# Spreading three bias rows with fp32 products on TensorE, adding epsilon on GpSimd, and a new order of every engine's work, in a graph transformer layer on eight cores

## Chip, cores and metric

The kernel runs on the 8 cores of one Trainium2 chip. Each core has 8 of the 64 graphs and a copy of all weights; the cores don't talk to each other. The metric is the device time of the slowest core, in microseconds (us).

## What is computed

For each graph of 128 nodes with 256 features the reference does one layer of masked attention and a two-layer perceptron:

```
nx  = layernorm(x, ln1_g, ln1_b)
q, k, v = nx @ Wq + bq, nx @ Wk + bk, nx @ Wv + bv        # 8 heads of 32
attn = softmax(where(adj, q k^T / sqrt(32), -1e9))
x   = x + (attn v) @ Wo + bo
nx  = layernorm(x, ln2_g, ln2_b)
out = x + gelu(nx @ W1 + b1) @ W2 + b2                    # 256 -> 1024 -> 256
```

`bv`, `bo` and `b2` are vectors of 256 values that are added along the features of rows whose partitions are nodes. They are therefore needed as rows that stand alike in all 128 partitions. The layer norm divides by the root of variance + 1e-5.

## The kernel before, in words

The 8 graphs of a core are worked in 4 pairs. A pair passes these stages: statistics and normalisation of x (`pair_stats`, `variances`, `inv_std`, `pair_norm`), transposes, a split of the normalised values into an upper and a lower fp32r half (`upper_half`, `lower_half`), the products for keys, queries and values (three fp32r products for one fp32 product), scores, a row minimum with the mask added (`scores_out`), exponentials (`exps`), normalisation by the reciprocal sums (`reciprocals`, `normalise`), transposes of the weights (`weights_transposed`, `weights_out`), weighted values, output projection, residual (`add_out_bias`, `residual`), the second norm (`stats_2`, `variances_2`, `inv_std2`, `norm_2`, `split_2`), and the perceptron (`up`, `up_out`, `gelu`, `split_h`, `down`, `add_mlp_bias`, `outputs`). The perceptron's weights are split too, in 8 parts (`mlp_upper` on VectorE, `mlp_lower` on GpSimd).

There is no scheduler at run time. Each engine's program is a list of calls written out by hand, one engine after another (GpSimd from line 340, ScalarE from 479, VectorE from 719, TensorE from 1055), and the engines meet by semaphores. An engine works its list strictly in order, so a call that waits holds back all behind it.

Places that the change touches:

- Loads stand in SyncE's queue, lines 244 to 260. The three bias rows are loaded as 128 copies each, with `partition_broadcast(P)`: `bv_rows` (line 251) ahead of pair 2 of x (`load_pair(2)`), `bo_rows` (254) ahead of the first perceptron weight, `b2_rows` (260) last. Their readers are `values_out` on VectorE (line 622), `add_out_bias` (315) and `add_mlp_bias` (336) on GpSimd.
- `variances` and `variances_2` on VectorE end in an addition of epsilon to two variances per partition (lines 580 and 676). GpSimd's `inv_std` and `inv_std2` (283, 329) then raise the sum to the power -0.5.
- The head of TensorE's list: warm-up products of the identity with itself (line 873), `transposed(0)`, the keys' and queries' products of pair 0 (lines 896 and 902), two more warm-ups, then `scores(0)`, with `transposed(1)` between its halves.
- VectorE's list puts `pair_stats(2)` and `variances(2)` ahead of `scores_out(0, 0)`:

```
            first_query_out(1)
            pair_stats(2)
            variances(2)
            scores_out(0, 0)
            upper_half(1)
```

Of the kernel before, what the change touches and what calls it, by code (L numbers as in the profile page):

```python
# [10 lines left out]
P = 128  # L11
# [5 lines left out]
def build_gnn_layer(nc, x, adj, columns, wq, wk, wv, bv, wo, bo, w1, w2, b2, out):  # L17
# [26 lines left out]
    with ctx:  # L44
# [30 lines left out]
        minus_half = sb("minus_half", [P, 2])  # L75

# [91 lines left out]
        bo_in = sem("bo_in")  # L168
        bv_in = sem("bv_in")
        b2_in = sem("b2_in")  # L170
# [63 lines left out]
        def _(sp):  # L234
# [10 lines left out]
            sp.dma_start(cols[:, :], columns).then_inc(cols_in, 16)  # L245
            load_wide(qkv_raw[:, Q, :, :], wq, qkv_in[Q])
# [13 lines left out]
            sp.dma_start(b2_rows[:, :], b2.partition_broadcast(P)).then_inc(b2_in, 16)  # L260
# [12 lines left out]
        def _(pool):  # L273
            nc.gpsimd.memset(ident[:, :], 0.0).then_inc(id_zero, 1)
            pool.wait_ge(id_zero, 1)
# [3 lines left out]
            nc.gpsimd.memset(minus_half[:, :], -0.5).then_inc(consts, 1)  # L279

            def inv_std(i):
# [30 lines left out]
            def add_out_bias(i):  # L312
                pool.wait_ge(bo_in, 16)
# [12 lines left out]
            def inv_std2(i):  # L326
                pool.wait_ge(var2_done, i + 1)
                gs = slice(2 * i, 2 * i + 2)
# [3 lines left out]
            def add_mlp_bias(i):  # L332
                pool.wait_ge(b2_in, 16)
# [6 lines left out]
            pool.wait_ge(consts, 2)  # L340
# [12 lines left out]
            normalise(0, 1)  # L353
            lower_half(2)
            normalise(1, 0)
            mlp_lower(0)
            normalise(1, 1)
            inv_std(3)
            normalise(2, 0)
            add_out_bias(1)  # L360
            normalise(2, 1)
            normalise(3, 0)
            lower_half(3)
# [837 lines left out]
```

## Time and profile before

| quantity | value |
|---|---|
| time, median of 3 runs (lowest to highest) | 107.68 us (107.46 to 107.81) |
| the profiled execution's own time | 108.15 us |
| its span on the slowest core, core 3 | 106.4 us |
| spans of the eight cores | 104.5 to 106.4 us |
| busy share: TensorE, VectorE, ScalarE, GpSimd | 92%, 72%, 70%, 48% |
| granted TensorE clock, all cores | 0.997 to 1.000 |

The profile is of one execution. Its times run from the span's start on the core that is looked at. PE is TensorE, DVE is VectorE, ACT is ScalarE, POOL is GpSimd, SP is SyncE, and a "q" behind the name is the engine's instruction queue, where loads are issued. L622 is line 622 of the kernel. A line of a timeline reads: start, duration, engine, line, operation, output<-input, count, and in brackets how long the engine was idle before and what ended that. Matmuls overlap in their pipeline, so one that is shown with 0.28 us lets the next start after less. An fp32 product that is neither a transpose nor fp32r shows as two records.

### The profile page before, as it was taken

The numbers are of one execution on the slowest core, as the hardware profiler recorded it, in microseconds if no ns is written. First come the engines' busy times: TensorE is split into PE (matmuls) and PEld (weight loads), VectorE is DVE, ScalarE is ACT, GpSimd is POOL, SyncE is SP. The second block draws the span as 40 slices with busy tenths as digits, with TensorE's granted clock in tenths as the row PEclk, the third lists the DMA queues.
The fourth block names the chain that finished last, engine by engine and source line by source line (L and its number), as shares of the span: only waits on it lengthen the run. The fifth ranks groups of instructions, "written<-read, shape, count | busy, mean of one in ns | idle before, by whom it ended". The sixth has DMA issues, their size and how long they took to land.

```text
span 106.4 us, 2777 instructions; the slowest of 8 cores (104.5 to 106.4 us)
## 1 busy us (share of the span) xinstructions
PE 98.1 (92%) x938; PEld 91.9 (86%) x938; DVE 77.1 (72%) x295; ACT 74.4 (70%) x241; POOL 51.2 (48%) x56
## 2 busy tenths in 40 slices
PE   4978996998969999998999999999999999999990
PEld 4956985986859899887989998999999999999990
DVE  0469769799797998999998788696937865301831
ACT  3238049998999979889219996587599994506900
POOL 2024857749978795977966596743600000000000
PEclk9999999999999999999999999999999999999998
DMA  2975999930000000000000000000000203000022
GB/s 46 267 203 76 243 228 246 359 116 5 0 6 0 0 6 3 0 0 0 0 6 3 3 0 6 0 0 3 6 0 0 99 0 105 0 0 0 2 103 99
DMA packets 5486, 5.96 MB, mean 56 GB/s; under 512 B 608, under 2 KB 5216, under 8 KB 5472
## 3 DMA queue, kind: packets, MB, share of 16 engines
q1 hardware_dynamic: 5056, 5.39, 18.6%
q10 hardware_dynamic: 416, 0.39, 1.3%
q8 instruction: 8, 0.13, 0.5%
q14 instruction: 6, 0.05, 0.1%
HBM read 4.73 MB, written 1.05 MB: 54 GB/s over the span
## 4 chain that ended last, share of the span: by engine, by line
PE 72%; DVE 9%; DMA 9%; SPq 3%; issue 3%; POOL 1%; DVEq 0%; POOLq 0%
PE bank L1048 21%; PE bank L1029 20%; DMA xs<-in_x 9%; PE bank L964 7%; PE bank L987 5%; PE bank L868 4%; PE bank L977 4%; PE bank L896 4%; DVE pw L634 3%; PE bank L902 2%; PE bank L950 2%; DVE pT L648 2%; PE bank L1001 2%; DVE stats L573 1%; POOL nt_lo L291 1%
## 5 line engine op out<-in xcount | busy, mean ns | idle before, releaser
L439 ACT ACTIVATE pw<-pw,min_z 128x128 f32<-128x128 f32 x64 | 24.8, 392 | 1.8 <-DVE min_z L634 1.8
L709 DVE TENSOR_TENSOR h_lo<-h_sb,h_hi 128x256 fp32r<-128x256 f32 x32 | 14.4, 458 | 12.4 <-ACT h_sb L476 12.3
L308 POOL TENSOR_TENSOR pw<-pw,rinv 128x512 f32<-128x512 f32 x16 | 16.8, 1058 | 7.0 <-DVE rinv L642 7.0
L1029 PE MATMUL bank<-n_hi,mlp_hi 128*128 128x256 f32 x64 | 18.9, 295 | 0.0
L1048 PE MATMUL bank<-mlp_hi,h_hi 128*128 128x256 f32 x64 | 18.2, 284 | 0.0
L1029 PE MATMUL bank<-n_lo,mlp_hi 128*128 128x256 f32 x64 | 18.0, 281 | 0.0
L1029 PE MATMUL bank<-n_hi,mlp_lo 128*128 128x256 f32 x64 | 18.0, 281 | 0.0
L1048 PE MATMUL bank<-mlp_lo,h_hi 128*128 128x256 f32 x64 | 17.9, 280 | 0.0
L1048 PE MATMUL bank<-mlp_hi,h_lo 128*128 128x256 f32 x64 | 17.9, 279 | 0.0
L634 DVE CUSTOM_DVE_ANT_0 pw<-bank,mask_add 128x128 f32<-128x128 f32 x64 | 14.3, 282 | 0.0
L472 ACT ACTIVATE h_hi<-bank,cols 128x256 fp32r<-128x256 f32 x16 | 8.0, 498 | 6.3 <-PE bank L1029 6.3
L1029 PEld LDWEIGHTS bank<-n_hi,mlp_hi 128*128 128x128 f32 x64 | 12.1, 188 | 0.3 <-issue 0.2
L439 ACT ACTIVATION_READ_ACCUMULATOR pw<-pw,min_z 128x1 f32 x64 | 12.2, 190 | 0.0
L1029 PEld LDWEIGHTS bank<-n_hi,mlp_lo 128*128 128x128 f32 x64 | 12.1, 189 | 0.0
L1048 PEld LDWEIGHTS bank<-mlp_lo,h_hi 128*128 128x128 f32 x64 | 12.0, 188 | 0.0
L1048 PEld LDWEIGHTS bank<-mlp_hi,h_hi 128*128 128x128 f32 x64 | 12.0, 188 | 0.0
L1029 PEld LDWEIGHTS bank<-n_lo,mlp_hi 128*128 128x128 f32 x64 | 12.1, 188 | 0.0
L1048 PEld LDWEIGHTS bank<-mlp_hi,h_lo 128*128 128x128 f32 x64 | 12.0, 188 | 0.0
L322 POOL TENSOR_TENSOR mlp_lo<-mlp_raw,mlp_hi 128x512 fp32r<-128x512 f32 x8 | 10.5, 1320 | 2.3 <-DVE mlp_hi L664 2.3
L964 PE MATMUL bank<-ident,pw 128*128 128x128 f32 x64 | 9.9, 278 | 1.0 <-DVE pT L648 0.9
L896 PE MATMUL bank<-nt_hi,wqkv_hi 128*128 128x256 f32 x32 | 8.9, 304 | 1.6 <-ACT nt_hi L415 0.7
L964 PEld LDWEIGHTS bank<-ident,pw 128*128 128x128 f32 x64 | 7.0, 140 | 2.3 <-issue 1.5
(80 smaller groups left out, 234.2 us busy)
## 6 DMA issues: line engine op xcount, KB each, us to landing
mlp_raw<-in_w SPq DMA_DIRECT2D x2, 1024.0 KB, 13.9
xs<-in_x SPq DMA_DIRECT2D x3, 256.0 KB, 9.7
out<-xs SPq DMA_DIRECT2D x3, 256.0 KB, 2.2
qkv_raw<-in_wk ACTq DMA_DIRECT2D x1, 256.0 KB, 4.0
qkv_raw<-in_wq SPq DMA_DIRECT2D x1, 256.0 KB, 5.2
qkv_raw<-in_wv SPq DMA_DIRECT2D x1, 256.0 KB, 6.4
wo_sb<-in_wo SPq DMA_DIRECT2D x1, 256.0 KB, 11.1
out<-xs SPq DMA_DIRECT2D x2, 128.0 KB, 1.7
```

What stands on the lines that cost most here:

```text
L308: nc.gpsimd.tensor_tensor(pw[:, u, hs, :], pw[:, u, hs, :], rinv[:, u, hs].unsqueeze(2).to_broadcast([P, HPT, S]), ALU.mult).then_inc(p_do ...
L322: nc.gpsimd.tensor_tensor(mlp_lo[:, n, part], mlp_raw[:, n, part], mlp_hi[:, n, part].bitcast(FP32), ALU.subtract)\
L439: nc.scalar.activation(pw[:, u, h, :], pw[:, u, h, :], ACT.Exp, bias=min_z[:, u, h:h + 1], scale=-1.0, accum_out=sums[:, u, h:h + 1]).then ...
L472: nc.scalar.activation(h_hi[:, n % HB, :], sums_of, ACT.Gelu, bias=b1_cols[:, f:f + 1]).then_inc(h_hi_done, 1)
L634: nc.vector.tensor_tensor_reduce(out=pw[:, u, h, :], in0=s_ps[j][:, g % 2, k, :], in1=mask_add[:, g, :], scale=-SCALE, scalar=3e38, op0=AL ...
L709: nc.vector.tensor_tensor(h_lo[:, n % HB, :], h_sb[:, n % 2, :], h_hi[:, n % HB, :].bitcast(FP32), ALU.subtract).then_inc(h_lo_done, 1)
L868: mm = nc.tensor.matmul(dst, a(k), b(k), start=(n == 0), stop=(n == len(terms) - 1))
L896: nc.tensor.matmul(dst, w[:, n, k, m * P:(m + 1) * P], nt_hi[:, i % 2, k, :], start=(k == 0 and w is wqkv_hi), stop=False)
L964: mm = nc.tensor.transpose(pt_ps[:, h, :], pw[:, g % NB, HPT * k + h, :], ident[:, :])
L987: mm = nc.tensor.matmul(wo_ps[:, b, :], oT[:, b, k, :], wo_sb[:, k, :], start=(k == 0), stop=(k == KT - 1))
L1029: mm = nc.tensor.matmul(up_ps(i, f), a[:, k, outs], b[:, i % 2, k, :], start=(n == 0), stop=(n == len(terms) - 1))
L1048: mm = nc.tensor.matmul(y_ps(i, j), a[:, n % HB, toks], b[:, f, :], start=(f == 0 and u == 0), stop=(f == FT - 1 and u == 2))
```

## The change

Three things change together.

1. The three bias vectors are loaded into one partition, by three loads right behind the one of `columns`, ahead of the queries' weight. TensorE multiplies a column of 128 ones with them (one product of 512 columns for `bv` and `bo`, one of 256 for `b2`), and ScalarE copies the two results from PSUM into `bias_rows`. This stands between `transposed(0)` and the first keys' product. The two warm-ups that stood ahead of `scores(0)` now stand behind these products. `scores(0)` waits until the copies are done, as it writes the same banks.
2. The addition of epsilon goes from VectorE to GpSimd, in front of each power.
3. The four compute engines' lists get a new order.

```diff
@@ sb tensors
-        bv_rows = sb("bv_rows", [P, H])
-        bo_rows = sb("bo_rows", [P, H])
-        b2_rows = sb("b2_rows", [P, H])
+        bias_one = sb("bias_one", [1, 3, H])
+        ones_one = sb("ones_one", [1, P])
+        bias_rows = sb("bias_rows", [P, 3, H])
+        bv_rows, bo_rows, b2_rows = (bias_rows[:, n, :] for n in range(3))
@@ sync
             sp.dma_start(cols[:, :], columns).then_inc(cols_in, 16)
+            for n, row in enumerate((bv, bo, b2)):
+                sp.dma_start(bias_one[:, n, :], row.partition_broadcast(1)).then_inc(bias_in, 16)
             load_wide(qkv_raw[:, Q, :, :], wq, qkv_in[Q])
...
-            sp.dma_start(bv_rows[:, :], bv.partition_broadcast(P)).then_inc(bv_in, 16)
             load_pair(2)
             load_wide(wo_sb[:, :, :], wo, wo_in)
-            sp.dma_start(bo_rows[:, :], bo.partition_broadcast(P)).then_inc(bo_in, 16)
...
-            sp.dma_start(b2_rows[:, :], b2.partition_broadcast(P)).then_inc(b2_in, 16)
@@ gpsimd
             def inv_std(i):
+                pool.wait_ge(mv_done, 2 * i + 2)
+                nc.gpsimd.tensor_tensor(var_eps[:, 2 * i:2 * i + 2], mv[:, 2 * i:2 * i + 2, 1],
+                                        eps[:, :], ALU.add).then_inc(var_done, 1)
                 pool.wait_ge(var_done, i + 1)
...
             inv_std(1)
+            weights_lo(V, slice(0, 2))
             masks(1)
-            masks(2)
-            masks(3)
-            weights_lo(V, slice(0, 2))
-            inv_std(2)
             lower_half(1)
             add_out_bias(0)
+            inv_std(2)
             normalise(0, 0)
+            masks(2)
...
             normalise(4, 1)
-            mlp_lower(1)
-            mlp_lower(2)
-            mlp_lower(3)
+            masks(3)
+            add_out_bias(1)
             normalise(5, 0)
             normalise(5, 1)
+            add_out_bias(2)
+            add_mlp_bias(0)
+            inv_std2(1)
             normalise(6, 0)
@@ scalar
+            def bias_rows_out(n):
+                act.wait_ge(rows_mm, n + 1)
+                if n == 0:
+                    nc.scalar.activation(bias_rows[:, 0:2, :], halves_of(2), ACT.Copy).then_inc(rows_done, 1)
+                else:
+                    nc.scalar.activation(bias_rows[:, 2, :], bank[3][:, 0:H], ACT.Copy).then_inc(rows_done, 1)
...
             weights_hi(K)
             first_upper()
+            weights_hi(Q)
+            bias_rows_out(0)
+            bias_rows_out(1)
             first_transposed_out()
-            weights_hi(Q)
+            keys_out(0, [0])
             weights_hi(V)
@@ vector
-                dve.wait_ge(mv_done, 2 * i + 2)
-                nc.vector.tensor_scalar(var_eps[:, 2 * i:2 * i + 2], mv[:, 2 * i:2 * i + 2, 1], EPS, None,
-                                        ALU.add).then_inc(var_done, 1)
...
             first_lower(0)
+            pair_stats(1)
+            variances(1)
             first_lower(1)
             weights_lo(Q, 0)
-            pair_stats(1)
-            variances(1)
+            pair_norm(1)
             first_query_out(0)
-            pair_norm(1)
             first_query_out(1)
+            upper_half(1)
+            scores_out(0, 0)
             pair_stats(2)
+            scores_out(0, 1)
             variances(2)
-            scores_out(0, 0)
-            upper_half(1)
-            scores_out(0, 1)
@@ tensor
+            def spread_biases():
+                pe.wait_ge(ones_done, 1)
+                pe.wait_ge(bias_in, 48)
+                nc.tensor.matmul(bank[2][:, :], ones_one[:, :], bias_one[:, 0:2, :], start=True, stop=True)\
+                    .then_inc(rows_mm, 1)
+                nc.tensor.matmul(bank[3][:, 0:H], ones_one[:, :], bias_one[:, 2, :], start=True, stop=True)\
+                    .then_inc(rows_mm, 1)
...
             transposed(0)
+            spread_biases()
+            warm_up(WARM[2])
             project_upper(K, k_ps(0, 0), 0, 0)
...
-            warm_up(WARM[2])
+            transposed(1)
             scores(0, [0])
-            transposed(1)
             scores(0, [1])
             values(0)
             second_keys()
             queries(1)
+            weights_transposed(0, 0)
             transposed(2)
             values(1)
-            weights_transposed(0, 0)
+            weights_transposed(0, 1)
             scores(1)
-            weights_transposed(0, 1)
```

Later in the lists, `mlp_upper` and `mlp_lower` of the perceptron's weights stand further apart (on VectorE, parts 3 to 7 come later), `weights_transposed` of several graphs stands ahead of the product that it followed, `out_projection(3)` comes behind the first `down`, and on VectorE `outputs` of a pair comes behind the `split_h` calls that it stood among (`outputs(2)` behind the very last one).

## Rows read from the trace of the kernel before

**Rows 1.** Cores: span, granted TensorE clock.

```profile
core 3: 106.4 us, clock 0.997
...
core 6: 104.5 us, clock 0.998
```

**Rows 2.** Timeline of DVE, first mask-and-minimum of the kernel, core 3, then core 6.

```profile
15.41 0.29 DVE L634 CUSTOM_DVE_ANT_0 pw<-bank,mask_add 128x128 f32<-128x128 f32 x1
...
13.87 0.29 DVE L634 CUSTOM_DVE_ANT_0 pw<-bank,mask_add 128x128 f32<-128x128 f32 x1
```

**Rows 3.** Windows of core 3: length, busy us of PE, PEld, DVE, ACT, POOL, clock, DMA.

```profile
15.00:50.00 35.00, 32.07 (x360) 28.94 (x360) 32.65 (x171) 32.12 (x134) 27.04 (x25) 1.00 0.21 61
...
50.00:103.00 53.00, 53.00 (x484) 51.77 (x482) 35.48 (x99) 36.14 (x97) 18.16 (x17) 1.00 0.05 17
```

**Rows 4.** The chain that ended last, core 3, around pair 2's load.

```profile
4.57 9.69 DMA xs<-in_x
...
14.28 0.75 DVE stats L573 x2
```

**Rows 5.** Loads and stores: issue to landing; issue of pair 1; landings of the pairs.

```profile
bv_rows<-in_bv SPq DMA_DIRECT2D x1, 128.0 KB, 8.4
...
out<-xs SPq DMA_DIRECT2D x3, 256.0 KB, 2.2
...
cols<-in_columns SPq DMA_DIRECT2D x1, 10.0 KB, 3.1
...
2.60 0.43 SPq L239 DMA_DIRECT2D xs<-in_x  x1
...
DMA to landing us min/median/max: 5.7/9.7/11.9
```

**Rows 6.** Windows of core 3 at the head, columns as in rows 3.

```profile
3.00:7.00 4.00, 3.84 (x19) 3.48 (x18) 1.88 (x8) 0.78 (x2) 0.71 (x1) 1.00 0.94 254
7.00:11.00 4.00, 2.99 (x21) 2.37 (x20) 3.79 (x13) 3.01 (x6) 1.46 (x3) 1.00 0.60 93
```

**Rows 7.** Timeline of core 3's head: transposes, first keys' product, second copy, last scores.

```profile
6.73 0.76 PE L886 MATMUL bank<-ident,nx 128*128 128x128 f32 x4 [0.16 <-DVE nx L589]
...
8.18 0.56 ACT L420 ACTIVATE nt_sb<-bank,cols 128x256 f32<-128x256 f32 x1
8.20 0.36 PE L896 MATMUL bank<-nt_hi,wqkv_hi 128*128 128x256 f32 x1 [0.70 <-ACT nt_hi L415]
...
13.71 0.73 PE L950 MATMUL bank<-k_sb,q_sb 32*128 32x128 f32 x16
```

**Rows 8.** Nearest to the new work: fp32 products (chain), warm-ups (timeline), PSUM copies (groups).

```profile
35.61 1.82 PE bank L987 x8
...
11.93 0.61 PE L873 MATMUL bank<-ident 128*128 128x128 f32 x4
...
L447 ACT ACTIVATE pT<-bank 128x512 f32<-128x512 f32 x8 | 4.7, 589 | 5.2 <-PE bank L964 4.7 <-PE bank L977 0.5
...
L426 ACT ACTIVATE k_sb<-bank,cols 128x256 f32<-128x256 f32 x8 | 3.3, 461 | 0.0
```

**Rows 9.** Timeline of core 3: small work of GpSimd.

```profile
5.52 0.71 POOL L283 TENSOR_TENSOR rstd<-var_eps,minus_half 128x2 f32<-128x2 f32 x1 [4.01 <-DVE var_eps L580]
...
10.44 0.40 POOL L302 TENSOR_SCALAR mask_add<-adj_u 128x256 f32<-128x256 uint8 x1
```

**Rows 10.** Single lines of VectorE: duration in ns, least, median, most.

```profile
L676 DVE TENSOR_SCALAR var_eps<-mv x4: 171/370/648, 39.3 to 73.3; 128x2 f32<-128x2 f32 x4
...
L695 DVE TENSOR_TENSOR n_lo<-n_sb,n_hi x4: 691/692/1647, 45.6 to 82.9; 128x512 fp32r<-128x512 f32 x4
```

**Rows 11.** Split of pair 1 (timeline) and the product behind it (chain), core 3.

```profile
58.35 0.69 DVE L695 TENSOR_TENSOR n_lo<-n_sb,n_hi 128x512 fp32r<-128x512 f32 x1
...
59.48 1.42 PE bank L1029 x12
```

**Rows 12.** The chain's last piece of work, core 3.

```profile
103.78 0.42 DVE xs L717
```

More of the change, by code:

```diff
@@ L167, in build_gnn_layer @@
         cols_in = sem("cols_in")
-        bo_in = sem("bo_in")
-        bv_in = sem("bv_in")
-        b2_in = sem("b2_in")
+        bias_in = sem("bias_in")
+        ones_done = sem("ones_done")
+        rows_mm = sem("rows_mm")
+        rows_done = sem("rows_done")
         wo_in = sem("wo_in")
@@ L344, in _ @@
             inv_std(1)
+            weights_lo(V, slice(0, 2))
             masks(1)
-            masks(2)
-            masks(3)
-            weights_lo(V, slice(0, 2))
-            inv_std(2)
             lower_half(1)
             add_out_bias(0)
+            inv_std(2)
             normalise(0, 0)
+            masks(2)
             normalise(0, 1)
+            normalise(1, 0)
             lower_half(2)
-            normalise(1, 0)
-            mlp_lower(0)
             normalise(1, 1)
             inv_std(3)
+            mlp_lower(0)
             normalise(2, 0)
-            add_out_bias(1)
+            mlp_lower(1)
             normalise(2, 1)
+            mlp_lower(2)
+            lower_half(3)
             normalise(3, 0)
-            lower_half(3)
-            add_out_bias(2)
             normalise(3, 1)
@@ L771, in _ @@
             scores_out(4, 1)
+            reciprocals(3, 1)
             residual(0)
@@ L776, in _ @@
             variances_2(0)
+            mlp_upper(3)
+            weights_out(3)
+            reciprocals(4, 1)
             scores_out(5, 0)
-            mlp_upper(6)
+            scores_out(5, 1)
             norm_2(0)
-            reciprocals(4, 1)
-            weights_out(3)
+            reciprocals(5, 0)
             values_out(3)
-            scores_out(5, 1)
+            scores_out(6, 0)
+            weights_out(4)
             split_2(0)
-            reciprocals(5, 0)
-            scores_out(6, 0)
-            scores_out(6, 1)
             reciprocals(5, 1)
-            weights_out(4)
-            reciprocals(6, 0)
             residual(1)
-            up_out(0, 0)
             stats_2(2)
@@ L795, in _ @@
             variances_2(1)
+            up_out(0, 0)
             weights_out(5)
+            scores_out(6, 1)
             up_out(0, 1)
+            reciprocals(6, 0)
             up_out(0, 2)
@@ L817, in _ @@
             up_out(1, 2)
+            weights_out(7)
             up_out(1, 3)
@@ L821, in _ @@
             split_h(0, 2)
+            mlp_upper(6)
             mlp_upper(7)
-            split_h(0, 3)
             residual(3)
             stats_2(6)
+            stats_2(7)
+            variances_2(3)
+            split_h(0, 3)
             split_h(0, 4)
             split_h(0, 5)
-            stats_2(7)
-            variances_2(3)
             norm_2(3)
@@ L837, in _ @@
             split_h(1, 4)
-            outputs(0)
             split_h(1, 5)
             split_h(1, 6)
+            split_h(1, 7)
+            outputs(0)
+            split_h(2, 0)
             split_2(3)
-            split_h(1, 7)
-            split_h(2, 0)
             split_h(2, 1)
+            outputs(1)
             split_h(2, 2)
@@ L848, in _ @@
             split_h(2, 5)
-            outputs(1)
             split_h(2, 6)
@@ L856, in _ @@
             split_h(3, 4)
-            outputs(2)
             split_h(3, 5)
@@ L860, in _ @@
             split_h(3, 7)
+            outputs(2)
             outputs(3)
@@ L942, in scores @@
                     pe.wait_ge(z_done, 2 * HEADS * i)
+                else:
+                    pe.wait_ge(rows_done, 2)
                 for k in ks:
@@ L1074, in _ @@
             queries(1)
+            weights_transposed(0, 0)
             transposed(2)
             values(1)
-            weights_transposed(0, 0)
+            weights_transposed(0, 1)
             scores(1)
-            weights_transposed(0, 1)
+            weights_transposed(1, 0)
             keys(2)
-            weights_transposed(1, 0)
+            weights_transposed(1, 1)
             queries(2)
-            weights_transposed(1, 1)
             weighted_values(0)
@@ L1099, in _ @@
             scores(3)
+            transposed_2(0)
             weights_transposed(4, 1)
             out_projection(1)
+            weights_transposed(5, 0)
             up(0, 0)
-            weights_transposed(5, 0)
+            weights_transposed(5, 1)
             up(0, 1)
-            weights_transposed(5, 1)
             up(0, 2)
```

112 lines of the change are left out of this document (54 added, 58 removed).

## The prediction

> **What bounds it now.** The time is that of the slowest core, so the list of cores comes first. Core 3 needs 106.4 us, core 6 with the same program 104.5 [rows 1]. The reason is seen at the first mask-and-minimum on VectorE: it starts at 15.41 us on core 3 and at 13.87 on core 6 [rows 2]. A start that is 1.54 later ends 1.9 later, so each us at this point costs the end one us or a little more (1.9 / 1.54 = 1.2). Why core 3 is late stands in its chain of waits: the load of pair 2 of x is issued at 4.57 and lands 9.69 later, at 14.26, and VectorE then does that pair's statistics from 14.28 [rows 4]. They stand ahead of the first `scores_out` in its list, while the last scores of pair 0 were ready at 13.71 + 0.73 = 14.44 [rows 7]. So about 1 us of core 3 is a load that came late, not work.
>
> Next the stages by windows. From 50 to 103 us TensorE is busy 53.00 of 53.00: that stage shifts as a whole, with whatever comes before it. From 15 to 50 it is busy 32.07 of 35.00, VectorE 32.65, ScalarE 32.12, GpSimd 27.04 [rows 3]. Nothing is idle for long there, and TensorE's 2.93 us of idle are all that a better order can win.
>
> **The loads.** `bv` in 128 copies stands right ahead of pair 2. It lands 8.4 us after its issue [rows 5], and between 7 and 11 us, where it is under way, the core moves 93 GB/s, against 254 between 3 and 7 [rows 6]. At the good rate its 128 KB would need 0.5 us; at 93 GB/s they need 1.4. Removing it brings pair 2 forward by 0.5 to 1.4 us. Against that stand three issues of 0.43 us, 0.47 with the gap, ahead of the queries' weight, pair 1 and the rest, less one removed ahead of pair 2: 0.9 later at worst for pair 2, 1.4 for pair 1, and nothing where the engines are full anyway (share 0.94 from 3 to 7 [rows 6]). Pair 1 was issued at 2.60 and landed 5.7 later, at 8.3 [rows 5]; I take 8.8, between 8.3 and 9.7. For pair 2 I take about 13. It hardly matters any more, since `pair_stats(2)` now comes behind the first `scores_out`. The other two broadcasts, 256 KB, fall late among loads that one weight split waits for; I count nothing for them.
>
> **The head of TensorE.** The new products wait for the third row's load. It takes pair 1's place, the fifth issue, at 2.60. The small load ahead of it, `columns`, took 3.1 [rows 5], which gives 5.7, ahead of the need at 7.5; with pair 1's 5.7 it would be 8.3, and everything behind on TensorE 0.8 later. I take no wait. The transposes end at 6.73 + 0.76 = 7.5, and the first keys' product starts at 8.20, when ScalarE has its operand [rows 7]. The nearest rows to the new products are the output projection's, fp32 with 128 rows: four of 256 columns (8 records) in 1.82, so 0.455 each. 768 columns cost 3 x 0.455 = 1.37. The two warm-ups take 0.5 (four records in 0.61, of which the last 0.1 overlaps what follows) [rows 8]. Keys then start at 7.5 + 1.37 + 0.5 = 9.4, 1.2 later. The lower bound of the products is nothing beyond the 0.7 of idle that stands there; the upper is twice the price, 2.7, as no row shows a product with one row of weights. I take 1.37, from rows of the same type. By the Trainium skill (TensorE: Matmul & The Clock Gate, Part 2) the number of rows makes no difference to a load of weights, and the sum would be the same.
>
> ScalarE's two copies (0.59 and 0.46 [rows 8]) stand ahead of its copy of the second transposed half, with the queries' weight. That copy, at 8.18 before [rows 7], comes at about 9.7; VectorE's lower half follows, and the second part of the keys' product ends near 11.1, some 1.4 later. The queries' product, which used to wait for GpSimd, now follows at once and ends at 12.5 (1.4 for twelve products of this shape [rows 11]). The warm-ups ahead of the scores are gone; the transposes of pair 1 and two halves of scores show as 0.76 and twice 0.73 [rows 7], and as each overlaps the next by some 0.2, they take 1.6. Last scores: 14.1, against 14.44. So the head costs TensorE 1.2 and gives it back. VectorE has split pair 1 by then and starts the first mask-and-minimum at 14.3, against 15.41: **minus 1.1** on core 3. On a core like 6 the same steps give 13.4 to 13.9 against 13.87, so about nothing: the gain is in the slow cores.
>
> **Epsilon.** VectorE loses eight additions of 0.17 to 0.65, at the median of four of them, 0.37, about 3 in all [rows 10]. GpSimd gains eight. An addition costs more than nothing and no more than the power of the same shape, 0.71; a pass over 256 elements takes 0.40 [rows 9]. I take 0.3, near the last, so 2.4 for the eight, of which five (1.5) lie from 15 to 50. GpSimd has 8 us to spare there [rows 3], so this is off the path; where a norm waits, it costs 0.1 to 0.3 and saves VectorE as much. Behind the wait for the variances now stand `normalise` and the masks. I count zero; the ends are minus 1 and plus 1.5.
>
> Here a rule is to be weighed. The same addition takes 0.17 once and 0.65 another time, and the lower split of a pair 0.69 or 1.65, where GpSimd was working [rows 10]. The Trainium skill (SBUF — State Buffer, Who interferes with whom) says that the port pair that VectorE shares with GpSimd is an exclusive lock, so that one blocks fully. By that rule the additions leave a queue where they were blocked, and GpSimd, now fuller, blocks others more often. That is the rival on the slow side.
>
> **The new order.** Pair 1 is split before the first scores are read, and GpSimd's lower half of it runs ahead of the keys' second product, which before left TensorE idle. `weights_transposed` stands ahead of long products. Of the 2.93 idle I take 0.4, with bounds of plus 1 (new waits) and minus 2.9. It is little because VectorE and ScalarE are over 91% busy there. At the tail `outputs(2)` moves behind the last split: its store lands within 2.2 us [rows 5], issued about 2 us ahead of the last sum at 103.78 [rows 12]. Nothing.
>
> **Sum.** 1.1 to 1.2 from the start of the scores and 0.4 from the order: 1.6. The profiled execution is 106.4 by span and 108.15 by its own time, so 104.8 and 106.55. The median of the runs is 107.68, 0.47 below that execution; I take the difference over: 106.1.
>
> **Rivals.**
> - *All idle goes.* Last scores 0.3 earlier on TensorE and none of the 2.93 idle left: 3.2 less, 104.5. For it: the idle pieces are single waits for one engine. Against it: three engines are over 91% busy. In part, 2 us or more, it has a chance of 0.17.
> - *The head eats it.* Pair 1 lands at 9.7, or the new products cost twice: scores are read at 15.2 or later, and the order wins nothing. 107.5. For it: every step of the head waits for the one before. Against it: the first half has 0.7 of idle to fill. 0.2, over half of it within the bound of no change.
> - *VectorE blocked by GpSimd*, slower. Place: `split_2` of pairs 1 and 2. The lower part costs 1.65 instead of 0.69 when blocked [rows 10], and the cast ahead of it as much again, so 1.9 a pair. After the split of pair 1 at 59.04 the product behind it starts at 59.48 [rows 11], so 0.44 is hidden and 1.5 goes to TensorE. Both pairs: 3.0 more, 107.68 - 1.6 + 3.0 = 109.1. It decides from 1.9 us of such blocking. For it: the first pair's split was blocked in the old order, and biases and masks are now packed around it. Against it: GpSimd often waits for `reciprocals` at those times. 0.15.
> - The forecast itself, 105.4 to 106.9: 0.48.
>
> About 0.3% (0.32 us) is what a measurement of this kernel can tell from no change: below 107.36 is faster, above 108.0 slower. Faster 0.73, the same 0.11, slower 0.16. The range takes in the forecast, most of the larger gain and the eaten one, 104.7 to 107.9.
>
> **What would show it.** Right: the slowest core's first mask-and-minimum starts near 14.3; two new PE groups of 0.9 and 0.45 us; keys start near 9.4; spans closer together than 1.9 us; no wait of VectorE for pair 2. Wrong: a later start than 15.2, PE idle over 2.9 from 15 to 50, or idle at all after 50; then the order, or GpSimd's locks (long casts), took it back.

## The result, and the profile after

The changed kernel takes 106.78 us (median of 4 runs, 106.55 to 106.82), the one before 107.75 beside it (4 runs, 107.46 to 107.82). The ratio is 0.9901 with a 95% interval of 0.988 to 0.9922: **1.07 us faster**, where 1.6 were forecast. It lies inside the range given, 0.7 above the forecast; most of the gain came from another step than the one that was to bring it. Some executions are slow, over 1.5% above the kernel's fastest or, in five runs of the experiment e5 and one of f1, with two to four cores at 0.83 to 0.88 of the clock: medians and ratios leave all of these out, and the counts of cores further down leave out those six.

| quantity | before | after |
|---|---|---|
| profiled execution's own time | 108.15 | 106.55 |
| its span, slowest core | 106.4 (core 3) | 104.8 (core 5) |
| spans of the eight cores | 104.5 to 106.4 | 103.5 to 104.8 |
| busy share: TensorE, VectorE, ScalarE, GpSimd | 92, 72, 70, 48% | 95, 73, 71, 51% |
| cores with a granted clock of about 0.984 | none | two |

The list of cores after (span, granted TensorE clock), the two last and one other:

```profile
core 2: 104.7 us, clock 0.983
core 3: 104.0 us, clock 1.000
core 5: 104.8 us, clock 0.984
```

The two last cores, 2 and 5, are the two with the lower clock. Next, VectorE's timeline after, first mask-and-minimum on cores 5 and 3, which answers to [rows 2]:

```profile
15.35 0.28 DVE L650 CUSTOM_DVE_ANT_0 pw<-bank,mask_add 128x128 f32<-128x128 f32 x1
...
14.57 0.28 DVE L650 CUSTOM_DVE_ANT_0 pw<-bank,mask_add 128x128 f32<-128x128 f32 x1
```

15.35 stands where 14.3 was forecast, and it is later than the 15.2 that the prediction named as its sign of being wrong. Against 15.41 of core 3 before, the head gave 0.06 us on the core that sets the time. Core 3, at full clock, has 14.57. The other late one is core 2 with 15.31; the remaining five lie at 13.64 to 14.59.

Why cores 5 and 2 are late is seen in the head of TensorE. Timeline of core 5 after:

```profile
6.28 0.76 PE L906 MATMUL bank<-ident,nx 128*128 128x128 f32 x4 [0.47 <-DVE nx L605]
6.97 1.12 PE L890 MATMUL bank<-bias_one,ones_one 1*128 1x512 f32 x2
...
8.58 1.22 PE L885 MATMUL bank<-ident 128*128 128x128 f32 x4
9.45 0.56 PE L916 MATMUL bank<-nt_hi,wqkv_hi 128*128 128x256 f32 x1
9.81 0.41 PE L916 MATMUL bank<-nt_hi,wqkv_lo 128*128 128x256 f32 x1
10.03 0.41 PE L916 MATMUL bank<-nt_hi,wqkv_hi 128*128 128x256 f32 x1
...
13.92 1.17 PE L972 MATMUL bank<-k_sb,q_sb 32*128 32x128 f32 x32
```

And the same places on core 3:

```profile
7.24 1.12 PE L890 MATMUL bank<-bias_one,ones_one 1*128 1x512 f32 x2
...
8.72 0.71 PE L885 MATMUL bank<-ident 128*128 128x128 f32 x4
9.19 0.36 PE L916 MATMUL bank<-nt_hi,wqkv_hi 128*128 128x256 f32 x1
9.40 0.28 PE L916 MATMUL bank<-nt_hi,wqkv_lo 128*128 128x256 f32 x1
9.51 0.28 PE L916 MATMUL bank<-nt_hi,wqkv_hi 128*128 128x256 f32 x1
...
13.15 1.17 PE L972 MATMUL bank<-k_sb,q_sb 32*128 32x128 f32 x32
```

Core 5 begins its spread products 0.27 earlier than core 3 (6.97 against 7.24) and its scores 0.77 later (13.92 against 13.15). Between them the warm-ups take 1.22 instead of 0.71, and the keys' products follow each other by 0.21 to 0.22 instead of 0.12. Windows of core 5 after at those places (length, busy us of PE, PEld, DVE, ACT, POOL, then the granted clock, DMA share and GB/s):

```profile
7.00:8.00 1.00, 1.00 (x4) 0.51 (x4) 1.00 (x3) 0.57 (x1) 0.00 (x0) 1.00 0.82 257
8.00:9.00 1.00, 1.00 (x5) 0.55 (x4) 0.76 (x3) 0.97 (x2) 0.26 (x1) 0.64 1.10 265
9.00:10.00 1.00, 1.00 (x6) 1.00 (x6) 0.91 (x5) 0.88 (x3) 0.88 (x2) 0.50 0.94 251
...
11.00:12.00 1.00, 1.00 (x8) 1.00 (x7) 0.73 (x2) 0.08 (x1) 0.23 (x1) 0.66 0.98 260
```

The granted clock falls to 0.50, 1.2 of 2.4 GHz, from about 8.3 us on, and is back before 12. What TensorE did just before is the one-row products, from 6.97 on, and from 7 us on it shows as busy 1.00 of 1.00. But ahead of the transposes at 6.28 it had waited 0.47 us for VectorE, and on core 2 it was idle for 0.12 at the same place. Core 1 waited longer there and kept its clock (timeline of core 1 after):

```profile
6.47 0.76 PE L906 MATMUL bank<-ident,nx 128*128 128x128 f32 x4 [0.89 <-DVE nx L605]
```

On the six cores other than 5 and 2 the clock stays at 1.00. The Trainium skill (TensorE: Matmul & The Clock Gate, Part 1) says that a clock gate follows how busy the array has been of late; here it closed about 2 us behind a wait of 0.47, in a stretch that the record calls wholly busy.

The bigger stages of core 5 after, answering to [rows 3, 6], and its loads (issue to landing):

```profile
7.00:11.00 4.00, 4.00 (x16) 3.06 (x16) 3.34 (x10) 2.41 (x5) 2.02 (x4) 0.66 0.92 259
15.00:50.00 35.00, 34.22 (x387) 31.84 (x384) 33.23 (x169) 31.95 (x134) 30.14 (x32) 1.00 0.09 30
```

```profile
mlp_raw<-in_w SPq DMA_DIRECT2D x2, 1024.0 KB, 10.3
xs<-in_x SPq DMA_DIRECT2D x3, 256.0 KB, 6.6
...
cols<-in_columns SPq DMA_DIRECT2D x1, 10.0 KB, 2.6
```

Between 7 and 11 us core 5 moves 259 GB/s where core 3 before moved 93, the pairs land after a median of 6.6 us instead of 9.7, and the perceptron's weights after 10.3 instead of 13.9. That is slowest core against slowest core. Before, only cores 3 and 5 were so slow there (93 and 113 GB/s); the other six moved 215 to 298 with the same 128-copy loads, and core 6 had its pairs after 6.7. After, all eight move 244 to 269. So the broadcasts don't slow every core; without them none is slow. From 15 to 50 TensorE is idle 0.78 us instead of 2.93. Its timeline has one wait of note left there; before, core 6 had four, of 0.35, 0.37, 0.98 and 0.69. After, core 5, with the scores of pair 2 behind it:

```profile
20.17 0.66 PE L986 MATMUL bank<-ident,pw 128*128 128x128 f32 x4 [0.57 <-POOL pw L315]
...
31.98 1.17 PE L972 MATMUL bank<-k_sb,q_sb 32*128 32x128 f32 x32
```

These scores start 31.98 - 15.35 = 16.63 after the first mask-and-minimum. On core 3 before it was 18.32, on core 6 17.84. From that first mask to TensorE's last product it is 86.8 us after (on cores 5 and 6 alike), against 88.3 on core 3 and 88.0 on core 6 before. So the stretch behind the head is 1.2 to 1.5 us shorter, and the head on the slowest core equal.

GpSimd's additions (groups, core 5 after: busy us, mean ns, idle before) cost what was taken for them, 0.3:

```profile
L336 POOL TENSOR_TENSOR var_eps<-mv,eps 128x2 f32<-128x2 f32 x4 | 1.3, 313 | 0.0
L287 POOL TENSOR_TENSOR var_eps<-mv,eps 128x2 f32<-128x2 f32 x4 | 1.1, 279 | 3.3 <-DVE mv L597 3.3
```

### The profile page after: what moved, and what is told of

Read it like the earlier page. It is cut to its first block, busy times and chain, and to the rows that moved or that the text cites. A ratio compares the mean times of both kernels' runs of the same rounds, so it can differ in the third digit from the quotient of the medians.

```text
span 104.8 us, 2790 instructions; the slowest of 8 cores (103.5 to 104.8 us)
## 1 busy us (share of the span) xinstructions
PE 99.2 (95%) x942; PEld 93.7 (89%) x942; DVE 76.3 (73%) x287; ACT 74.7 (71%) x243; POOL 53.4 (51%) x66
## 4 chain that ended last, share of the span: by engine, by line
PE 75%; POOL 10%; ACT 4%; DMA 3%; DVE 2%; issue 2%; POOLq 0%; DVEq 0%
PE bank L1070 22%; PE bank L1051 22%; PE bank L1009 7%; PE bank L986 6%; PE bank L916 4%; POOL pw L315 3%; PE bank L880 3%; DMA xs<-in_x 3%; POOL nt_lo L298 2%; PE bank L972 2%; POOL rstd L290 2%; PE bank L999 2%; PE bank L1023 2%; ACT nt_sb L425 2%; PE bank L922 2%
## 5 line engine op out<-in xcount | busy, mean ns | idle before, releaser
L721 DVE TENSOR_TENSOR h_lo<-h_sb,h_hi 128x256 fp32r<-128x256 f32 x32 | 15.1, 479 | 12.9 <-ACT h_sb L493 12.9
L916 PE MATMUL bank<-nt_hi,wqkv_hi 128*128 128x256 f32 x32 | 9.5, 318 | 0.0
L493 ACT ACTIVATE h_sb<-bank,cols 128x256 f32<-128x256 f32 x16 | 7.8, 485 | 1.7 <-DVE h_lo L721 1.7
## 6 DMA issues: line engine op xcount, KB each, us to landing
mlp_raw<-in_w SPq DMA_DIRECT2D x2, 1024.0 KB, 10.3
```

What stands on the lines that cost most here:

```text
L493: nc.scalar.activation(h_sb[:, n % 2, :], sums_of, ACT.Gelu, bias=b1_cols[:, f:f + 1]).then_inc(gelu_done, 1)
L721: nc.vector.tensor_tensor(h_lo[:, n % HB, :], h_sb[:, n % 2, :], h_hi[:, n % HB, :].bitcast(FP32), ALU.subtract).then_inc(h_lo_done, 1)
L916: nc.tensor.matmul(dst, w[:, n, k, m * P:(m + 1) * P], nt_hi[:, i % 2, k, :], start=(k == 0 and w is wqkv_hi), stop=False)
```

## The experiments

Three questions were open. Does the clock's fall come from the products with one row, and what does it cost? What do the loads give by themselves? Is the long stage's gain the order's, or epsilon's? The table has all runs; "low cores" counts, over all runs of a kernel, the cores whose mean granted clock is below 0.99, mostly 0.98, which is what the dip in the head leaves.

| kernel | spread | order | epsilon | median us | ratio to before (95%) | low cores |
|---|---|---|---|---|---|---|
| changed | 1 row | new | GpSimd | 106.78 | 0.9901 (0.988 to 0.9922) | 10 of 32 |
| f4_changed_again | 1 row | new | GpSimd | 106.58 | 0.9865 (0.982 to 0.9909) | 14 of 48 |
| e7_warm_first | 1 row, warm-ups first | new | GpSimd | 106.32 | 0.9879 (0.9819 to 0.9938) | 4 of 48 |
| e5_spread_alone | 1 row | old | VectorE | 108.21 | 1.0026 (0.9988 to 1.0063) | 10 of 56 |
| e1_old_loads | none, 128 copies | new | GpSimd | 106.66 | 0.991 (0.9873 to 0.9946) | 6 of 88 |
| e4_bv_behind | none, `bv` later | old | VectorE | 107.47 | 0.9982 (0.9952 to 1.0011) | 4 of 96 |
| e3_rows97 | 97 rows | new | GpSimd | 106.07 | 0.984 (0.9807 to 0.9872) | 0 of 40 |
| h2_rows97_again | 97 rows | new | GpSimd | 106.10 | 0.9823 (0.9781 to 0.9865) | 0 of 48 |
| f5_rows97_no_warm | 97 rows, no warm-ups | new | GpSimd | 106.23 | 0.9844 (0.9792 to 0.9896) | 0 of 48 |
| f1_rows97_eps_dve | 97 rows | new | VectorE | 107.36 | 0.9948 (0.9926 to 0.997) | 0 of 88 |
| f2_rows97_alone | 97 rows | old | VectorE | 106.84 | 0.9908 (0.9874 to 0.9941) | 0 of 48 |
| g1_old_order_eps_pool | 97 rows | old | GpSimd | 108.23 | 1.0011 (0.9981 to 1.0041) | 0 of 96 |
| h1_no_eps | 97 rows | new | left out | 106.62 | 0.9878 (0.9833 to 0.9922) | 0 of 48 |

The kernel before had medians of 107.71 (beside e1 to e5), 107.89 (beside e7, f1, f2, f4) and 108.14 (beside f5, g1, h1, h2), with 29 low cores among 504, 17 of them in the last of these sets, where its median is highest. The 97-row kernel repeats within 0.03 us (106.07, 106.10), so medians of kernels are compared directly too.

### The clock

**e3_rows97.** The same products and the same sums, with the weights in 97 rows instead of one: 96 rows of zeros, which VectorE writes in 0.70 us while it would wait for x, and the bias in row 96. TensorE waits for the zeros as well.

```diff
-        bias_one = sb("bias_one", [1, 3, H])
-        ones_one = sb("ones_one", [1, P])
+        bias_one = sb("bias_one", [97, 3, H])
+        ones_one = sb("ones_one", [97, P])
...
-                sp.dma_start(bias_one[:, n, :], row.partition_broadcast(1)).then_inc(bias_in, 16)
+                sp.dma_start(bias_one[96:97, n, :], row.partition_broadcast(1)).then_inc(bias_in, 16)
...
+            nc.vector.memset(bias_one[0:96, :, :], 0.0).then_inc(zeros_done, 1)
```

> The changed kernel with the same products over 97 rows in place of one: rows 0 to 95 are zeros, set by VectorE at the start, row 96 holds the biases. The products' times are the same. Theory (products of one row leave TensorE's clock to fall on some cores, to 1.2 GHz between 8 and 11.5 us): with 97 rows fewer cores, or none, fall; no core has a mean granted clock of 0.98, the slowest span is 104.6 or less, and the time is 106.1 to 106.5. Rival (the clock falls because of the pauses and transposes ahead of them, or of the zeros, whatever the rows): 2 to 4 cores of each run still show 0.98 and the time stays at 106.5 to 106.9.

Measured: 106.07 us, and no core below 0.99 in any run. Core 5's spread and warm-ups in e3 (timeline):

```profile
7.16 1.02 PE L894 MATMUL bank<-bias_one,ones_one 97*128 97x512 f32 x2
...
8.46 0.61 PE L888 MATMUL bank<-ident 128*128 128x128 f32 x4
```

One of its windows (columns as above):

```profile
9.00:10.00 1.00, 1.00 (x10) 0.93 (x8) 1.00 (x3) 0.62 (x2) 0.67 (x2) 1.00 0.81 247
```

The spread takes 1.30 us with 97 rows (7.16 to 8.46), where with one row it took 1.48 on a core at full clock (core 3 after, 7.24 to 8.72), and the clock stays at 1.00. First masks: 13.66 to 14.69 on the eight cores, so the 15.3 are gone. The time falls by 0.5 to 0.7 us against the changed kernel, a little below the 106.1 to 106.5 that the theory expected.

The profiles also answer whether the wait ahead of the transposes is the cause by itself. Three profiled executions have one-row products right behind the transposes (changed, f4, e5). Of their 24 cores nine were idle for 0.12 us or more between 4.5 and 7 us, and four of these nine fell (0.46, 0.12, 0.50 and 0.18 of idle); of the 15 without such idle time none did. The seven profiled executions with 97 rows have 20 cores with such idle time, up to 0.61, and none fell. So in these traces it took both, a wait and one-row products behind it. How long the wait was does not decide: cores with 0.86 and 0.89 kept their clock.

**e5_spread_alone.** The kernel before, its lists untouched, with the loads and the one-row products of the change.

```diff
-            sp.dma_start(bv_rows[:, :], bv.partition_broadcast(P)).then_inc(bv_in, 16)
...
+            for n, row in enumerate((bv, bo, b2)):
+                sp.dma_start(bias_one[:, n, :], row.partition_broadcast(1)).then_inc(bias_in, 16)
...
             transposed(0)
+            spread_biases()
...
             weights_hi(Q)
+            bias_rows_out(0)
+            bias_rows_out(1)
```

> The kernel before with only the bias rows spread by products with ones (one-partition loads behind that of the columns, products behind the first transposes, ScalarE's copies behind that of the queries' weight); orders and epsilon as before. Theory: the head alone gains little or nothing, since the products cost 1 us ahead of the keys and pair 2's statistics are no longer late: first mask-and-minimum at 14.5 to 15.5 on the slowest core, against 15.41, 91 us from there to the end, time 107.2 to 107.9. Rival (the loads are the gain): time 106.9 or less.

Measured: 108.21, no faster than before, and above what either side expected. Of the seven runs that count, six have one to three low cores and take 108.16 to 108.36; the one without takes 106.82. Windows of core 4, the last one in the profiled run (span 106.5, first mask at 15.97, the others at 13.75 to 14.53):

```profile
8.00:9.00 1.00, 1.00 (x7) 0.67 (x6) 0.97 (x4) 1.00 (x3) 0.04 (x1) 1.00 1.05 263
9.00:10.00 1.00, 1.00 (x7) 1.00 (x6) 1.00 (x5) 1.00 (x3) 0.97 (x1) 0.50 1.04 309
10.00:11.00 1.00, 1.00 (x7) 1.00 (x6) 0.45 (x4) 0.48 (x2) 0.84 (x2) 0.50 0.92 251
```

The fall is there with the old lists too, in six of seven runs, so the products bring it and not the new order.

**f2_rows97_alone.** e5 with the 97-row edit of e3.

> The kernel before with only the bias rows spread, by products over 97 rows; orders and epsilon as before. Theory (the products with one row alone gained nothing because the clock fell; the loads as such gain a little, since no core waits for pair 2): no core at 0.98, time 106.7 to 107.2, slowest span about 105. Rival (the spread itself costs what it gains even at full clock): 107.4 to 108.0.

Measured: 106.84 (106.80 to 107.04), 0.9908, no low core. That is the value of e5's one run without a low core, 106.82. So with old lists the spread is worth about 1.0 us (0.9908 of 107.89), as the theory had it, and the one-row form loses all of it to the clock: a run with a low core takes 1.3 to 1.5 us more there.

**f4_changed_again** and **e7_warm_first**, side by side. f4 is the changed kernel; e7 puts the warm-ups, which multiply 128 rows, ahead of the spread instead of behind it:

```diff
-            spread_biases()
-            warm_up(WARM[2])
+            warm_up(WARM[2])
+            spread_biases()
```

> The changed kernel as it is, on the chip of the runs beside it. Both theories: 0.988 to 0.992 of the kernel before, with 1 to 4 cores of most runs at a mean granted clock of 0.98, and the slowest core among them.

> The changed kernel with the two warm-ups ahead of the products with ones instead of behind them. Theory (products of one row don't count as work for the clock): the same number of one-row products follows the same amount of full ones, so 1 to 4 cores of each run still fall to half clock, and the time stays within 0.3 us of the changed kernel's. Rival (the pause and the short transposes ahead of the products let the clock fall, and full products placed there hold it): no core at 0.98, time 106.1 to 106.4.

Measured: the six runs of f4 have 1, 0, 6, 0, 3 and 4 low cores. Without any they take 105.97 and 106.15, with some 106.58 to 106.75, and 108.31 where one core fell to 0.968. e7 has 0, 2, 0, 1, 1 and 0: without 105.98 to 106.09, with 106.55 to 107.50. So in the new order a low core costs 0.5 us and sometimes more, and without one the one-row kernel is as fast as the 97-row one. Fewer cores fell in e7 (4 of 48 against 14 of 48, six runs each), but not none: where the warm-ups stand may shift the odds and doesn't remove the cause. Neither side's count came out. Which of the cores that waited will fall stays open.

**f5_rows97_no_warm.** e3 without the two warm-ups behind the spread:

```diff
             spread_biases()
-            warm_up(WARM[2])
```

> The 97-row kernel without the two warm-ups behind the products with ones. Theory (97-row products hold the clock up by themselves): keys start 0.2 to 0.5 earlier, but their second part waits for ScalarE's copies anyway, so the time is 0 to 0.3 us lower, and no core is at 0.98. Rival (the warm-ups hold the clock): some cores at 0.98 and the time 0.3 us or more higher.

Measured: 106.23 (0.9844), no low core, 0.13 from h2 beside it. With 97 rows these warm-ups neither hold the clock nor cost anything that counts.

**h2_rows97_again.** e3's kernel once more, beside the last set.

> The 97-row kernel once more, beside its variants on one chip. Both theories: 0.982 to 0.987 of the kernel before, no core at a granted clock of 0.98.

Measured: 106.10, 0.9823. It is the fastest kernel of the study together with e3.

### The loads

**e4_bv_behind.** The kernel before, with one line moved:

```diff
-            sp.dma_start(bv_rows[:, :], bv.partition_broadcast(P)).then_inc(bv_in, 16)
             load_pair(2)
+            sp.dma_start(bv_rows[:, :], bv.partition_broadcast(P)).then_inc(bv_in, 16)
```

> The kernel before with one line moved: the load of bv in 128 copies stands behind that of pair 2. Theory: that load is what makes pair 2 late on the slow cores, so pair 2 lands by 13 on all cores, no core's VectorE waits for it, the first mask-and-minimum starts at 14.5 at the latest and the slowest core's span falls from about 106 to 105.2 or less; time 106.6 to 107.1. Rival (the late landing is HBM traffic of all cores, whatever the order): a core still waits for pair 2 until 14 or later, and the time is within 0.3 us of 107.7.

Measured: 107.47, 0.9982, no difference that counts, as the rival said, but not for its reason: no core waits for pair 2. The theory had the masks nearly right and the time wrong by 0.4 or more. The wait for pair 2 is gone: the first masks lie at 13.80 to 14.61 on all cores, core 3's at 13.95. The last core is now core 0, with 105.7. VectorE and TensorE on core 0 (timelines):

```profile
20.32 1.31 DVE L664 CAST mlp_hi<-mlp_raw 128x512 fp32r<-128x512 f32 x1 [0.45 <-DMA mlp_raw<-in_w]
...
32.94 1.17 PE L950 MATMUL bank<-k_sb,q_sb 32*128 32x128 f32 x32
```

VectorE waits 0.45 us for the first perceptron weight, which stands behind the broadcasts in the queue, and the cast that follows takes 1.31. The scores of pair 2 start 32.94 - 14.61 = 18.33 after the first mask, against 17.84 on an undisturbed core before. Core 3 before has 18.32 as well, and its VectorE had waited for the same weight:

```profile
21.26 1.16 DVE L664 CAST mlp_hi<-mlp_raw 128x512 fp32r<-128x512 f32 x1 [0.60 <-DMA mlp_raw<-in_w]
```

So the late load had a second victim: with pair 2 cured, the next load in the row is what is late. f2, where no 128-copy load is left, has spans of 104.4 to 105.0 on all eight cores.

**e1_old_loads.** The changed kernel with the three 128-copy loads in their old places and no spread products.

```diff
-            for n, row in enumerate((bv, bo, b2)):
-                sp.dma_start(bias_one[:, n, :], row.partition_broadcast(1)).then_inc(bias_in, 16)
...
+            sp.dma_start(bv_rows, bv.partition_broadcast(P)).then_inc(bv_in, 16)
             load_pair(2)
...
             transposed(0)
-            spread_biases()
             warm_up(WARM[2])
```

> The changed kernel with the bias rows loaded as 128 copies each in their old places: no products with ones, no copies by ScalarE, new orders and epsilon on GpSimd kept. Theory (the new order brings the larger part of the gain behind the start of the scores, and the loads only repair the head): the stretch from the first mask-and-minimum to the end stays near 89.5 us, where the kernel before has 91.0, the load of pair 2 is late again but no longer stands in front of the scores, keys start at 8.2, and the first mask-and-minimum starts between 14.0 and 14.6 on most cores; the slowest core's span is 104.3 to 105.0 and the time is 106.2 to 106.9. Rival (the bias products are what gains): GpSimd's first bias addition waits for its late row load at about 17.7, the normalisation behind it comes 1 us later, and the time is 107.5 or more.

Measured: 106.66, 0.991, as the theory had it (106.2 to 106.9). That is the ratio of the changed kernel, 0.9901. So the new order with epsilon brings the whole gain without the spread, and the one-row spread adds nothing to it; with 97 rows it adds 0.6 us (106.07). That is less than the 1.0 of the old lists, where pair 2's statistics still stand ahead of the first scores. The runs of e1 without a low core take 106.21 to 107.02, the others 107.48 and more. Here too a core can fall to half clock, but the rows before it look otherwise. Core 1's windows (span 105.7, first mask at 16.20):

```profile
10.00:11.00 1.00, 0.18 (x2) 0.18 (x2) 1.00 (x5) 0.00 (x0) 0.39 (x2) 1.00 0.99 155
11.00:12.00 1.00, 1.00 (x7) 1.00 (x8) 0.41 (x2) 0.76 (x2) 0.66 (x1) 0.67 0.91 102
12.00:13.00 1.00, 1.00 (x7) 1.00 (x6) 0.68 (x3) 0.60 (x2) 0.62 (x1) 0.50 0.84 154
```

TensorE waited for VectorE here, busy 0.18 of the stretch from 10 to 11, and fell after that idle time; it had also been idle for 0.98 between 4.5 and 7. Cores 2, 4 and 6 have the same 0.18 and stayed at 1.00. With one-row products a core fell after as little as 0.12 of idle.

### The order and epsilon

Four kernels make a square, all with the 97-row spread so that the clock is out of it:

| | epsilon on VectorE | epsilon on GpSimd |
|---|---|---|
| old order | 106.84 (f2) | 108.23 (g1) |
| new order | 107.36 (f1) | 106.07, 106.10 (e3, h2) |

**f1_rows97_eps_dve.** e3 with the eight additions back on VectorE:

```diff
-                pool.wait_ge(mv_done, 2 * i + 2)
-                nc.gpsimd.tensor_tensor(var_eps[:, 2 * i:2 * i + 2], mv[:, 2 * i:2 * i + 2, 1],
-                                        eps[:, :], ALU.add).then_inc(var_done, 1)
...
+                dve.wait_ge(mv_done, 2 * i + 2)
+                nc.vector.tensor_scalar(var_eps[:, 2 * i:2 * i + 2], mv[:, 2 * i:2 * i + 2, 1], EPS, None,
+                                        ALU.add).then_inc(var_done, 1)
```

> The 97-row kernel with the addition of epsilon back on VectorE, order kept. Theory (epsilon on GpSimd is off the path and frees VectorE of additions that GpSimd blocked): slower than the 97-row kernel by 0.1 to 0.5 us, 106.2 to 106.6. Rival (GpSimd's fuller queue is what costs, so the addition is cheaper on VectorE): 105.9 or less.

Measured: 107.36 (107.39 over all of its runs, the value in g1's expectation), that is 1.3 more than e3, where 0.1 to 0.5 was expected, and 0.5 more than f2 beside it. Timeline of core 6 in f1 at pair 2's variances:

```profile
24.22 1.04 POOL L313 TENSOR_TENSOR pw<-pw,rinv 128x512 f32<-128x512 f32 x1
24.30 0.98 DVE L596 TENSOR_SCALAR var_eps<-mv 128x2 f32<-128x2 f32 x1
...
26.04 0.42 DVE L680 CAST mlp_hi<-mlp_raw 128x512 fp32r<-128x512 f32 x1
```

And the same stretch in e3:

```profile
24.24 0.26 DVE L653 CUSTOM_DVE_ANT_0 pw<-bank,mask_add 128x128 f32<-128x128 f32 x1
24.27 1.04 POOL L316 TENSOR_TENSOR pw<-pw,rinv 128x512 f32<-128x512 f32 x1
...
25.06 0.54 DVE L683 CAST mlp_hi<-mlp_raw 128x512 fp32r<-128x512 f32 x1
```

GpSimd begins a long normalisation 0.08 ahead of an addition that takes 0.17 when it is alone [rows 10]. The addition ends 0.02 after GpSimd does (25.28 against 25.26), and VectorE's next cast comes 0.98 later than in e3, where VectorE reads PSUM meanwhile. The Trainium skill (SBUF — State Buffer, Who interferes with whom) has the rule for this: of VectorE in a mode with two ports and GpSimd, whichever comes first has the shared pair for its whole instruction, and the other blocks fully; the rows agree with it, 0.98 against 0.17. The scores of pair 2 start 17.32 after the first mask instead of 16.64, the first `up` 31.6 instead of 30.92.

**g1_old_order_eps_pool.** f2 with the additions on GpSimd, the reverse of f1's edit.

> The 97-row spread in the old orders with epsilon on GpSimd, the fourth corner of the square of orders and places of epsilon (old orders with VectorE 106.84, new orders with VectorE 107.39, new orders with GpSimd 106.07). Theory (a VectorE addition that GpSimd blocks costs in any order, and the new orders only pay once it is gone): 106.2 to 106.6, so that epsilon on GpSimd gains 0.2 to 0.6 here and the new orders 0.2 to 0.5 on top. Rival (the gain of epsilon on GpSimd exists only in the new orders, which were made for it): 106.8 or more.

Measured: 108.23, 1.4 more than f2 by the medians and 1.1 by the ratios (1.0011 against 0.9908). The theory (106.2 to 106.6) was wrong here and the rival right: the gain is there only in the new order. GpSimd in g1, core 6 (timeline):

```profile
10.80 0.20 POOL L288 TENSOR_TENSOR var_eps<-mv,eps 128x2 f32<-128x2 f32 x1
...
11.85 1.37 POOL L310 TENSOR_SCALAR mask_add<-adj_u 128x256 f32<-128x256 uint8 x3
13.30 1.27 POOL L304 TENSOR_TENSOR wqkv_lo<-qkv_raw,wqkv_hi 128x512 fp32r<-128x512 f32 x1
```

The last of these in f2, core 6:

```profile
12.61 1.27 POOL L299 TENSOR_TENSOR wqkv_lo<-qkv_raw,wqkv_hi 128x512 fp32r<-128x512 f32 x1
```

GpSimd's queue is 0.7 late in g1, and a whole pass of masks stands between the norm's factor and the values' weight. The first mask comes at 14.52 instead of 14.05, and from there to TensorE's end it is 88.9 instead of 87.9. That the old list of GpSimd has no slack at these places, and that the new one, which puts the masks apart and `weights_lo(V)` first, has it, is read from these rows and not tested by itself; beside g1 the new list takes 106.10 (h2).

**h1_no_eps.** e3 with no addition of epsilon at all; the power is taken of the variances as they are.

```diff
-                nc.gpsimd.tensor_tensor(var_eps[:, 2 * i:2 * i + 2], mv[:, 2 * i:2 * i + 2, 1],
-                                        eps[:, :], ALU.add).then_inc(var_done, 1)
-                pool.wait_ge(var_done, i + 1)
```

> The 97-row kernel without the addition of epsilon on any engine: the power is taken of the variance itself. It shows what the eight additions of 0.3 us still cost on GpSimd. Theory (they are off the path): within 0.3 us of the 97-row kernel. Rival (GpSimd's queue is on the path from 15 to 50 us, as the chain of the changed kernel has it there at 10%): faster by 0.5 us or more.

Measured: 106.62, that is 0.5 *slower* than with the additions (h2 beside it), which neither side expected. Timeline of core 6 in h1:

```profile
40.34 1.98 DVE L694 TENSOR_SCALAR nx<-xs,mv,rstd 128x256 f32<-128x256 f32 x2
...
40.90 1.27 POOL L320 TENSOR_TENSOR xs<-xs,bias_rows 128x512 f32<-128x512 f32 x1
...
42.37 0.66 PE L1021 MATMUL bank<-ident,nx 128*128 128x128 f32 x4 [0.44 <-DVE nx L694]
```

And in e3:

```profile
40.81 0.91 DVE L700 TENSOR_SCALAR nx<-xs,mv,rstd 128x256 f32<-128x256 f32 x2
...
41.65 1.29 POOL L323 TENSOR_TENSOR xs<-xs,bias_rows 128x512 f32<-128x512 f32 x1
```

GpSimd, with less to do, is early by a little and begins `add_out_bias` in the middle of VectorE's normalisation instead of at its end. The normalisation takes 1.98 instead of 0.91, and TensorE waits 0.44. The scores of pair 2 had still been 0.2 ahead (16.43 after the first mask, against 16.64); the first `up` comes 31.29 after it instead of 30.92. So the eight additions are no cost that shows in this order: without their 2.4 us a long pass of GpSimd meets VectorE at this place.

## Why the prediction was right, and where it was not

- **Loads: right as mechanism, larger in reach.** The rate between 7 and 11 us rose from 93 GB/s (core 3 before) to 259 (core 5 after), though six cores before had 215 to 298 under the same loads, `columns` landed after 2.6 (the 3.1 of before were taken), nothing waited for the bias rows, and VectorE has no wait for pair 2. But "I count nothing for them", of the other loads behind the broadcasts, was wrong. e4 shows that curing pair 2 alone gives 0.9982: the perceptron's first weight is late next and costs 0.5 of its own. The step asked only who waited on core 3, not what is late next. The factor of 1.2 between a late start and a late end was this, too: of the 1.9 between cores 3 and 6, 1.5 is the first mask and 0.3 the wait for the weight.
- **Price of the spread: right within 0.1.** 1.37 was taken for the products; from their start to the warm-ups it is 1.48 on core 3. Keys start at 9.19, where 9.4 was forecast. The row count made a small difference after all, 1.30 with 97 rows, and it made the one that the prediction didn't weigh: with one row the clock can fall. The Trainium skill (TensorE: Matmul & The Clock Gate, Part 2), which the prediction named here, says it of the load of weights; the products as a whole took 1.48 with one row and 1.30 with 97.
- **The head on the slowest core: the step that failed.** "minus 1.1", to 14.3, was worked out with every later product at its usual price. On cores at full clock the chain came out within 0.3: scores end at 14.32 (14.1), first mask 14.57 (14.3). On cores 5 and 2 the clock fell to half for some 3 us from the end of the one-row products on, and the first mask came at 15.35 and 15.31. Gain 0.06 instead of 1.1. The rival "the head eats it" (15.2 or later) was right on that point with another cause, neither a late pair 1 nor doubled products. For cores like 6 "13.4 to 13.9" was too early too: 14.59, and only core 4, with 13.64, lies in it.
- **Order: mis-sized.** 0.4 was taken; the stretch from the first mask to TensorE's end is 1.2 (core 6 against core 6) to 1.5 (core 5 against core 3) shorter, and idle from 15 to 50 went from 2.93 to 0.78. Of the 1.5, 0.3 is the late weight load that core 3 had. Between two kernels with the same spread, f2 and e3, it is 87.9 against 86.8, and the new lists don't bring the first mask forward (13.87 to 14.56 on the eight cores of f2, 13.66 to 14.69 in e3). The reason given for taking little, that VectorE and ScalarE are over 91% busy there, didn't hold: their share is nearly the same after (33.23 and 31.95 of 35, against 32.65 and 32.12), and TensorE's idle pieces were single waits that went.
- **Epsilon: its price was right and its worth wrong.** 0.3 an addition was taken, 0.28 and 0.31 are measured. "I count zero" fails: alone in the old order the move costs 1.1 to 1.4 (g1), in the new order it gains 1.3 (f1 against e3), a little beyond the end of minus 1 that was given. It and the new order each lose alone and gain 0.75 together, so there was no sum of two terms to make.
- **VectorE blocked by GpSimd** was the rival on the slow side. The blocking is real, but in the changed kernel the split of the lower half takes 692 or 693 ns each time on core 5, never 1.65 us, so it didn't happen at `split_2`. It showed in f1 and in h1, at other instructions.

So the 1.07 came with two misses of opposite sign: a head that gave 1.0 less than forecast on the slowest core, an order that with epsilon gave 0.8 to 1.1 more. That the time lies in the range is in part luck. By medians: loads and spread without the fall 1.0, order and epsilon together 0.75 on top, and the fall takes back 0.5 to 0.7. Taken the other way round, order and epsilon bring 1.0 by themselves (e1) and the 97-row spread 0.6 on top, so these two share a part of their gain.

**The best version** is the change with the spread over 97 rows: 106.07 and 106.10 us, 0.984 (0.9807 to 0.9872) and 0.9823 (0.9781 to 0.9865) of the kernel before, where the change as made has 0.9901 and 0.9865.

## What to carry to other kernels

Look at the granted clock by windows on every core, not at TensorE's busy share, wherever products with one row stand in the head behind a wait of TensorE. Here, padding them with 96 rows of zeros cured it and cost TensorE no time (1.30 against 1.48). A move of small work between VectorE and GpSimd and the order around it have to be tried together, as here each of them lost time alone and both together won it. And after a late load has been cured, ask which load is late next, on the core that would then be last.

## What the runs showed that was not expected

- Products with one row of weights let TensorE's clock fall to 0.50 on some cores, in a stretch in which it shows as busy all the time, in the profiles always 2 to 3 us behind a wait of 0.12 to 0.50: 28 of 128 core-runs of the one-row kernels with the new order, 10 of 56 with the old one, and none of 416 with 97 rows.
- The kernels with 128-copy loads have such low cores too, but fewer (6 of 88 in e1, 4 of 96 in e4, 29 of 504 before). In e1's profile the fall came after a wait of TensorE, not in a busy stretch.
- Leaving out eight additions made the kernel 0.5 us slower (106.62 against 106.10).
- An addition of 128x2 values on VectorE took 0.98 us instead of 0.17 beside a GpSimd pass of 1.04.
